# Projection matmuls in two runs of four behind the exponential's score matmuls, in an attention and feed-forward kernel

## The edit

In heads 1 to 3 of a chunk the projections stood behind each step's score and mask matmuls, as 3, 3 and 2. Now they stand between the shifted scores and the scores of steps 0 and 1, four each, and step 2 has none. The transpose of the maxima at the end of head 1 thus stands behind a mask matmul, no longer behind a projection. The four tiles of the weighing stand together behind step 1 of head 0, where tile 0 stood there and tiles 1, 3, 2 behind step 2. In the shifted scores the tile order within a step is reversed: in step 1 tile 3 (128 columns) comes ahead of tile 1 (384), and both keep their columns in the bank.

```diff
--- before.py
+++ after.py
@@ -1029,12 +1029,11 @@
                     pe.wait_ge(m_placed[c % 2], (c // 2 + 1) * 32)
                 u = 3 * h + k
                 need(pe, exp_done, u - 1)
-                at = 0
-                for t in T_TILES[k]:
+                for t in T_TILES[k][::-1]:
                     n = S - t * P
+                    at = S - P if t == 3 else 0
                     last = pe.matmul(bank[3 + u % 2][:, at:at + n], k_st[0:K_EXP, s, h % 4, t * P:(t + 1) * P],
                                      q_st[0:K_EXP, s, h % 4, t * P:S], start=True, stop=True)
-                    at += n
                 last.then_inc(t_done, 1)
 
             def weigh_values(c, tiles):
@@ -1080,14 +1079,11 @@
                         transpose_tokens(*tokens_at(c, 0))
                     for k in range(3):
                         shifted_scores(h, k)
+                        if i > 0 and k < 2:
+                            between(c, 8 * (i - 1) + 4 * k, 8 * (i - 1) + 4 * k + 4)
                         scores(h + AHEAD, k)
-                        if i > 0:
-                            between(c, 8 * (i - 1) + 3 * k, 8 * (i - 1) + min(3 * k + 3, 8))
-                        if i == 0 and c > 0:
-                            if k == 1:
-                                weigh_values(c - 1, (0,))
-                            if k == 2:
-                                weigh_values(c - 1, (1, 3, 2))
+                        if (i, k) == (0, 1) and c > 0:
+                            weigh_values(c - 1, (0, 1, 3, 2))
                         if (i, k) == (1, 0) and tokens_at(c, 1) is not None:
                             transpose_tokens(*tokens_at(c, 1))
                     if i == 1 and c + 1 < CHUNKS:
```

## The computation

```python
def attention(x, w_attn, b_attn, w_proj, b_proj):      # x: (4, 512, 512)
    q, k, v = split(x @ w_attn + b_attn, 3)             # 32 heads of 16
    scores = einsum('bqhd,bkhd->bhqk', q, k) / 16
    scores = where(causal, scores + slopes * rel, -inf)
    attn = softmax(scores)
    return einsum('bhqk,bkhd->bqhd', attn, v).reshape(B, S, 512) @ w_proj + b_proj

def ffn(x, w_gate, w_up, w_down):
    return (silu(x @ w_gate.T) * (x @ w_up.T)) @ w_down.T

x = x + attention(layernorm(x), ...)
x = x + ffn(layernorm(x), ...)
```

## The kernel as it stood

| | |
|---|---|
| time, median of 3 | 933.24 us (924.01 to 940.93) |
| the profiled execution's own time | 938.51 us |
| its span in the profile | 936.8 us |
| TensorE matmuls busy | 866.1 us (92%) |
| VectorE busy | 477.8 us (51%) |
| ScalarE busy | 365.6 us (39%) |
| GpSimd busy | 182.4 us (19%) |
| mean granted TensorE clock | 0.979 |
| 100 to 300 us: TensorE / VectorE / ScalarE busy, granted clock | 189.90 / 136.19 / 111.22 us, 0.97 |
| 300 to 500 us: the same | 191.06 / 137.02 / 110.48 us, 1.00 |
| 560 to 936 us (feed-forward): the same | 370.43 / 116.74 / 78.16 us, 1.00 |

### One profiled run, no edit

The page is one execution under the profiler, slowest core; times in us unless marked ns, Lnnn a source line. Parts: engine busy times, 40 slices in busy tenths (PEclk is TensorE's granted clock), DMA queues, the critical chain, the costliest instruction groups (busy, mean ns, idle before and its releaser), DMA issues. The chain is left out here.

```text
span 936.8 us, 13759 instructions
## 1 busy us (share of the span) xinstructions
PE 866.1 (92%) x5088; PEld 581.4 (62%) x5088; DVE 477.8 (51%) x931; ACT 365.6 (39%) x693; POOL 182.4 (19%) x337
## 2 busy tenths in 40 slices
PE   1999899999999999999998749999999999999998
PEld 1755355555545555555543338887888788878886
DVE  6487576666767676765864144443122312231223
ACT  4345465564556555565545423332111211121111
POOL 4123233342333333423332400000000000000000
PEclk9999899999999999999999879999999999999999
DMA  8764454564555455726453236201200120012001
GB/s 266 195 219 138 110 175 146 170 171 151 186 179 149 128 166 177 241 86 193 132 161 102 91 124 259 88 15 58 78 1 0 56 79 0 0 53 81 0 0 45
DMA packets 70562, 109.33 MB, mean 117 GB/s; under 512 B 13395, under 2 KB 38662, under 8 KB 70505
## 3 DMA queue, kind: packets, MB, share of 16 engines
q1 hardware_dynamic: 68457, 108.32, 36.6%
q10 hardware_dynamic: 2048, 0.27, 0.2%
HBM read 65.97 MB, written 42.32 MB: 116 GB/s over the span
## 5 line engine op out<-in xcount | busy, mean ns | idle before, releaser
L811 DVE TENSOR_REDUCE bm<-bank 128x3 f32<-128x384 f32 (+1 forms) x384 | 221.9, 595 | 105.4 <-PE bank L1013 102.4
L673 ACT ACTIVATE pt<-bank 128x512 f32<-128x512 f32 (+1 forms) x384 | 196.6, 527 | 168.0 <-PE bank L1035 162.0
L1035 PE MATMUL bank<-q_st,k_st 116*128 116x512 bf16 (+3 forms) x512 | 137.5, 310 | 24.0 <-ACT pt L673 11.9
L1011 PE MATMUL bank<-k_st,q_st 97*128 97x512 bf16 (+3 forms) x512 | 142.1, 303 | 6.7 <-DVE bm L811 6.3
L1115 PE MATMUL bank<-fT_hi,wgu_hi 128*128 128x512 f32 x352 | 138.7, 394 | 5.6 <-DVE wgu_lo L1276 3.5
L1304 DVE TENSOR_TENSOR gu<-bank,silu 128x512 f32<-128x512 f32 x44 | 30.4, 692 | 220.1 <-issue 130.6
L1115 PE MATMUL bank<-fT_lo,wgu_hi 128*128 128x512 f32 x352 | 138.2, 393 | 0.0
L1115 PE MATMUL bank<-fT_hi,wgu_lo 128*128 128x512 f32 x352 | 137.7, 391 | 0.0
L1035 PEld LDWEIGHTS bank<-q_st,k_st 116*128 116x128 bf16 x512 | 41.7, 98 | 139.1 <-ACT pt L673 74.4
L1013 PE MATMUL bank<-mask_qk,identb 128*128 128x128 bf16 x512 | 106.6, 220 | 0.0
L583 POOL TENSOR_SCALAR_AFFINE_SELECT pt<-pt 128x256 f32<-128x256 f32 x128 | 52.6, 411 | 203.6 <-ACT pt L673 203.5
(11 more groups left out here) (95 smaller groups left out, 1220.4 us busy)
## 6 DMA issues: line engine op xcount, KB each, us to landing
stack_dram<-part SPq DMA_DIRECT2D x32, 384.0 KB, 2.6
q_st<-stack_dram SPq DMA_DIRECT2D x32, 384.0 KB
k_st<-stack_dram SPq DMA_DIRECT2D x32, 384.0 KB
stack_dram<-part SPq DMA_DIRECT2D x32, 256.0 KB, 3.1
pv_dram<-weighed SPq DMA_DIRECT2D x32, 256.0 KB, 4.2
weighed<-pv_dram SPq DMA_DIRECT2D x17, 256.0 KB
xt<-x SPq DMA_DIRECT2D x16, 256.0 KB, 4.3
stack_dram<-part SPq DMA_DIRECT2D x32, 128.0 KB, 3.6
```

Source lines behind the costliest of these rows:

```text
L673: act.activation(pt[:, h % PT_RING, COL0[k]:COL0[k] + WIDE[k]], bank[3 + (3 * h + k) % 2][:, 0:WIDE[k]], ACT.Exp, scale=1.0 / HD).then_inc ...
L811: dve.tensor_reduce(bm[:, h % 4, BM_AT[k]:BM_AT[k] + BM_N[k]], bank[k][:, 0:BM_N[k] * P].rearrange("p (n q) -> p n q", q=P), AX.X, ALU.max ...
L1011: pe.matmul(bank[k][:, at:at + n], q_st[0:K_MAX, s, h % 4, t * P:(t + 1) * P], k_st[0:K_MAX, s, h % 4, 0:n], start=True, stop=False)
L1035: last = pe.matmul(bank[3 + u % 2][:, at:at + n], k_st[0:K_EXP, s, h % 4, t * P:(t + 1) * P], q_st[0:K_EXP, s, h % 4, t * P:S], start=True ...
```

## A guess before measuring

TensorE was taken to bound the attention stage; 933 - 12.5 - 4 + 13 + 1 gave about 930 us, put at 928 us for possible hidden slack in the chain, range 914 to 941 us.

## Timing with the edit

Change in run time: +1.1%.

The changed kernel takes 943.02 us in the median of its runs (935.57 to 952.78); the kernel before, run beside it, 932.93 us (924.01 to 942.25). The ratio is 1.0112, with a 95% interval of 1.0093 to 1.0131: slower by 1.1%, some 10 us. The profiled execution took 942.46 us, with a span of 940.8 us. The profile of the kernel before, at 938.51 us, is of one of its slower executions, 5.6 us over its median, so the two profiles show only 4 us of the 10.

The account below looks back on a forecast made before the run.

Parts of the forecast that it names:

- 1 for all else: Outside the Q tile's chain: perhaps 1 us more of new waiting, for uneven steps elsewhere.
- the entries into projection runs: Attention stage, TensorE: 252 entries behind a mask matmul become 168 behind 512 or 384 columns, removing about 12.5 us.
- some 4 us from the joined weighing and the maxima's transpose: Attention stage, TensorE: joining the weighing and moving that transpose save an estimated 4 us, from smaller gaps between matmuls.
- The 0.05 us for each entry into a run of projections: TensorE, behind a mask matmul: the larger weight load is not covered, so about 0.05 us shows at each entry.
- The Q chain: Last head of 13 Q-tile chunks: later VectorE remainder, ScalarE second part and exponential; about 1 us each, 13 us.
- TensorE is the bound; other engines cost time only where a wait reaches it: Attention stage, first 0.55 of the span: the prediction's premise that TensorE limits the time; no size of its own.
- The way to the other side that was named (945 us): Q chunks: delayed chain also holds GpSimd's third part and masking, so joined weighing waits, another microsecond in 13 chunks.

## Afterwards

### Why the prediction was wrong

The prediction said 928 us with a range to 941 us, and a small gain. The kernel takes 943.0 us against 932.9 us, 1.1% slower. With a gain of some 23 us in place of 16.5 us, what the change gives back is some 33 us, where the prediction had 14 us: 13 for one chain of the Q tile and 1 for all else. That 1 us, and the joined weighing taken for a pure gain, are the steps that failed.

The main cause is two placements that each make TensorE wait on something that is not faster for it. One is the four projections ahead of the score matmuls in the last head of each chunk. The other is the joined weighing, which lets two 512 KB weight loads start 0.06 us behind the small transfer of the row maxima in chunk 28. With both taken away, and all else of the change kept, the kernel took 929.9 us, 0.9944 of the kernel before (0.9912 to 0.9976).

- **The gain was real and was under-sized.** The prediction took 12.5 us from the entries into projection runs and some 4 us from the joined weighing and the maxima's transpose. A clean chunk went from 14.43 to 13.60 us. By runs with the parts alone, 0.25 us of that is the weighing, 0.37 us heads 1 and 2 (with the moved transpose of the maxima and the reversed tile order, which no run tried apart), and 0.2 us head 3. Over 28 chunks the total is 23 us at most. The 0.05 us for each entry into a run of projections was sized about rightly: nine entries in a chunk make 0.45 us, and heads 1 to 3 gained 0.57 us. The joined weighing was sized too small, at 0.25 us in each of 28 chunks or 7 us, where it and the maxima's transpose had 4 us together. It gains less net: with it, the token transposes wait twice for VectorE, 1.7 us in all, in every profile that has it joined and in no other.

- **The Q chain was forecast rightly as a mechanism, was priced too high as a wait, and isn't the whole cost of head 3.** The prediction said that four projections ahead of the scores hold back VectorE's remainder, then ScalarE's second part and the exponential behind it, about 1 us in each of 13 chunks. In the trace TensorE waits 0.91 to 0.97 us for that exponential at five chunk starts, and all its waits on ScalarE from 50 to 500 us grew from 5.0 to 9.5 us, not by 13 us. Moving Q's parts behind the exponentials cut them to 3.3 us, but took only 0.3% off, which is within the noise (1.0083, from 1.0047 to 1.0119, against 1.0112). Putting the whole of head 3 back took off more: 1.0112 became 1.0038, and, without the collision of the transfers, 1.0054 became 0.9944. With the weighing left split, it took 1.0116 to 0.9989. So head 3 costs 0.7 to 1.3% net, 7 to 12 us, and what the chain doesn't explain of it reaches TensorE in another way. In the changed kernel the waits on VectorE's block maxima were 11.8 us against 6.1 us before, and with heads 1 and 2 moved alone 7.4 us. But with head 3 put back, the weighing joined and the weight loads held back they were still 11.7 us, in a kernel that is faster, and with only Q's parts reordered in the kernel before they were 9.4 us, in a kernel that is no slower. How head 3's cost divides between late exponentials, late block maxima and the clock isn't settled.

- **"TensorE is the bound; other engines cost time only where a wait reaches it" was true, and this is the step that failed: far more waits reached it than the 1 us allowed for all but the Q chain.** From 50 to 500 us the waits of TensorE went from 22.2 to 41.1 us, 4.5 us of this on ScalarE, 5.7 us on VectorE's block maxima and 5.0 us on the maxima's transfer. The prediction followed one chain and the order of the engines, and took no account of the transfers. Where TensorE comes 0.8 us sooner in a chunk, a transfer that landed just in time can land late; this is the likely reading. An example is the division of the attention values in VectorE's order, which waits for their load, with the block maxima behind it: TensorE waited 2.84 us there in the changed kernel, and 0.56 us at the same place before. That the transfers are what keeps the wait on block maxima at 11.7 us with both causes taken away is a reading of the trace too; no run tried either.

- **The collision of the transfers was missed.** The prediction took the joined weighing for a pure gain. Alone, it made the kernel slower by 1.2% (1.0116, from 1.0070 to 1.0162, in four runs). With the two early weight loads made to wait for the maxima, the same kernel was at 1.0033, and the whole change went from 1.0112 to 1.0054. That is 0.6 to 0.8% by the ratios. By the profiles it is 3 to 8 us at one place in the program: the three chunks around it took 42.7 to 46.5 us in four profiles with the collision, and 38.7 to 39.9 us in three with the loads held back. In the changed kernel TensorE waited 4.05 us there and then ran at half clock. The Trainium skill ("DMA: Bandwidth & Descriptors", Issuing engines are not separate DMA queues) states that transfers started by different engines run on the same 16 DMA engines and interleave; the runs agree, with 5.5 to 6.5 us from the issue of the maxima's transfer to its use where the loads are issued up to 0.06 us behind it, 2.9 us where they come 0.82 to 0.84 us behind, and 2.5 us where they wait.

- **The clock was left out of the sum, and how much it cost isn't settled.** Every wait was priced at its own length. The mean granted clock fell from 0.981 to 0.973, which by time and clock is an estimated 7.5 us of the 9 to 10 us lost. But the clock doesn't go with the loss from kernel to kernel: with the weighing joined alone it was 0.980, in a kernel that loses 1.2%, and with Q's parts behind the exponentials 0.970, in one that loses 0.8%. It belongs to the longest waits, and no run set it apart from them.

- **The way to the other side that was named (945 us) had about the right size by luck.** It had the late Q chain hold back GpSimd's masking and with it the joined weighing. Between 50 and 500 us no matmul of the changed kernel is listed as waiting on GpSimd. GpSimd does stand in the collision, the other way round: the joined weighing makes its masking late, VectorE waits 0.72 us for the bias behind that, and the maxima's transfer is issued 3.18 us and not 2.41 us behind their transpose.

### What to carry to other kernels

Price a reordering on the bounding engine twice: what its own instructions gain, and, for each thing that the other engines issue in order, whether its start moves later while its user comes sooner. For every small transfer on the path, look at what large transfer is issued within a microsecond of it, since a shift of some 0.8 us between two issuing engines was worth 3 to 8 us here. And test the parts of a bundled change apart and together: of this one, the joined weighing and the moved projections each cost 1.2% alone, and what was left without the two causes gains 0.6%.

### What the runs showed of the hardware

A wait of some microseconds on TensorE can cost more than its length. Behind waits of 4.05 and 2.84 us the same projection or weighing matmuls ran at a granted clock of 0.50 to 0.64 over the next 4 us, with projections 0.43 us from one to the next and not 0.23 us; in the 4 us behind that the clock was back at 0.94 to 0.95. Behind waits of 1.91 and 1.60 us in the same profile it stayed at 1.00.

Two 4 KB transfers issued 0.04 to 0.06 us ahead of two 512 KB loads took 5.5 to 6.5 us until they were used, in all four profiles with that order. With a lead of 0.82 to 0.84 us it was 2.9 us (four profiles), and with the loads held back 2.5 us (three).

A 0.19 us weight load showed nothing behind a matmul of 512 columns (0.23 us) and 0.05 us behind one of 128 columns (0.06 us).
